# Bias rows on SyncE, an earlier store of the self rows, and owner scatters ahead of bias gathers

## The chip, the cores and the metric

The kernel runs on one core of a Trainium2 chip. Its time is the device time of one execution in microseconds; each version has a median over several. PE is TensorE, DVE is VectorE, ACT is ScalarE, POOL is GpSimd, SP is SyncE, which here only issues DMAs. Lines (L962) are lines of the kernel before.

## What is computed

One layer on 625 nodes of 512 values, in three branches and a last stage:

```
xn = layernorm(x)
x  = x + relu(x_self[node_type] + b_self[node_type] + segment_sum(xr[edge_type, src] + b_rel[edge_type], dst))
       + linear_attention(xn; Wqkv, temperature, Wproj, bproj)
x  = x + switch_ffn(layernorm(x))        # 16 experts, capacity 46, one expert per token
```

Here `xr = xn @ W_rel[r]` for 3 relations and `x_self = xn @ W_self[t]` for 3 node types. There are 10,625 edges. In the last stage a token takes the output of the expert that its logits choose, plus that expert's bias, times its routing probability; a token beyond the capacity keeps its input times that probability.

## The kernel before

**Tiling.** The 625 nodes are 5 tiles of T = 125 rows. Matrices are split in two fp16 parts (hi and lo), and a product is three fp16 matmuls for each of the 4 row blocks of 128 of a weight matrix.

**Order of work.** One list, `TASKS`, is walked by PE, ACT and DVE, each of which does its part of a task in the order of the list; semaphores tie them together. SP and POOL have programs of their own, written out by hand. The list goes: products of attention (k, v, q) and relations (r0, r1, r2), then 7 "self" jobs, and beside these 20 windows ("win", L805), each of which counts the edges of 32 destination rows into `at_sb`. For a window POOL makes five one-hot tiles (`row_onehots`, L695) and DVE the others. The projection (L924, "y") ends this part. Then comes the aggregation ("agg", L962): for each of 5 tiles, 30 matmuls of counts (`at_sb`) by relation products (`xr`). After it are layernorm, logits, routing, the dispatch of tokens to slots (L995), and 16 experts "e0" to "e15" (L1013).

**Bias rows.** `xr` has two rows more than a tile, 125 and 126, which hold the relation biases and the self biases, and row 126 of `at_sb` holds the node types; so the aggregation adds the biases by itself. These rows are written by 15 small DMAs from `brow_hi`, `brow_lo` and `brow` (L732, L734, L737), issued by POOL. The first aggregation matmul waits for all of them (`s_brows`).

**Self rows.** The self products are computed with nodes sorted by type. POOL stores them to a scratch in DRAM (`sorted_y`, L722) and gathers them back in node order by 5 indirect DMAs (L725). DVE waits for these (`s_yback`) at the end of the first aggregated tile (L1447).

**Expert weights.** SP loads every weight matrix into one of three `stage` buffers, in the order of `MATS` (... r2, s0, s1, s2, e0, e1, ...), and waits before each load until the matrix that was in the buffer is used up (L589). Experts e0 to e5 are split in their natural layout (ACT L1072, DVE L1325) and then turned by two DMA transposes each, issued by SP (L564 for hi, L567 for lo). So SP does: transposes of e2, wait until they have landed, load of e5; transposes of e3, wait, load of e6; and so on. Experts from e6 on are turned by PE (L781) out of `stage`, four "turns" each, and copied out by ACT (L1036, hi) and DVE (L1161, lo). The turns of e6 stand in the list after the 2nd to 5th aggregated tile, those of e9 to e15 between the matmuls of e1 to e14. The three PSUM banks `tbank` are used in turn, so a turn on PE waits until the turn or dispatch three before it has been read by ACT and DVE.

**Owners and expert biases.** After the routing POOL gathers each token's expert bias (`bias_tok`, in `xr`, 5 indirect DMAs, L752), scatters for each slot which token owns it (5 indirect DMAs into `owner_scratch`, L757), waits for these, and loads `owner` (L762). DVE scales each pair of experts by `owner` (L1542), first after e1. DVE task "base" (L1522, L1526, one for each tile) adds what is not an expert product; it needs all 5 bias gathers. When all 5 are done SP stores `x_sb` to `out` (L583), and after that POOL adds the experts' rows to `out` by 8 indirect DMAs (L769).

The functions which the diff touches:

## Time and profile before

| | us |
|---|---|
| median of 3 runs | 317.74 (314.63 to 320.73) |
| the profiled execution, its own time | 317.1 |
| its span, first to last instruction | 315.2 |
| PE busy | 266.5 (85%) |
| DVE busy | 215.9 (69%) |
| POOL busy | 160.6 (51%) |
| ACT busy | 122.2 (39%) |
| mean granted TensorE clock | 0.935 of full |

The page puts PE on 58% of the chain that ended last, POOL on 20%, DVE on 6% and DMA on 5%. PE is the busiest engine, and in the page's row of 40 slices (7.9 us each) its busy tenths are 8 or 9 nearly everywhere, with a hole of two slices (2 and 0) from 173 to 189 us, and a slice of 5 from 260 to 268 us. The row PEclk, the clock granted to PE, has 8 and 5 tenths in the two slices of the hole. POOL is busy up to 185 us and mostly idle after it. The row DMA, the mean busy share of the 16 DMA engines, has 9 tenths in both slices of the hole.

### The profile page before, as it was taken

How to read it: one execution, taken by the hardware profiler on the slowest of the kernel's cores; microseconds unless marked ns; L12 is line 12 of the kernel's file. 1: busy time of each engine (PE TensorE's matmuls, PEld its weight loads, DVE VectorE, ACT ScalarE, POOL GpSimd, SP SyncE). 2: the span in 40 equal slices, each digit the busy share in tenths (PEclk: the TensorE clock that was granted, in tenths of full speed). 3: DMA queues.
4: the chain of work that ended last, by engine and by line, in shares of the span. 5: the costliest groups of instructions: out<-in, count | busy, mean ns of one | idle time of the engine just before them, and what ended most of it. 6: DMA issues, size and time to landing. Idle time of an engine off the chain costs nothing.

```text
span 315.2 us, 4384 instructions
## 1 busy us (share of the span) xinstructions
PE 266.5 (85%) x1388; PEld 151.5 (48%) x1388; DVE 215.9 (69%) x519; ACT 122.2 (39%) x202; POOL 160.6 (51%) x214
## 2 busy tenths in 40 slices
PE   0589998999999999999799209999977985999960
PEld 0435556554444455444344104555565554677730
DVE  4745676784998998998754400887878657667860
ACT  1333310534254555644332200442154343566640
POOL 8923590397979998999553940000010850034311
PEclk9979999999999999999899858999975999899995
DMA  6981404159914344074758997399433534198211
GB/s 191 333 165 72 134 11 137 40 170 232 278 26 138 133 132 139 1 137 148 123 195 197 130 256 156 98 124 238 135 133 133 182 117 135 58 304 234 36 19 18
DMA packets 45252, 44.46 MB, mean 141 GB/s; under 512 B 28331, under 2 KB 28489, under 8 KB 45232
## 3 DMA queue, kind: packets, MB, share of 16 engines
q1 hardware_dynamic: 40160, 36.12, 43.2%
q0 software_dynamic: 5072, 8.09, 11.1%
q8 instruction: 11, 0.18, 0.3%
q14 instruction: 9, 0.07, 0.1%
HBM read 33.14 MB, written 5.81 MB: 124 GB/s over the span
## 4 chain that ended last, share of the span: by engine, by line
PE 58%; POOL 20%; issue 6%; DVE 6%; DMA 5%; ACT 1%; POOLq 1%; ACTq 0%
PE mbank L793 25%; PE mbank L962 10%; POOL onehot_l L695 10%; PE tbank L781 8%; PE mbank L1013 7%; PE abank L805 3%; DMA at_sb<-brow 2%; DMA sorted_y_scratch<-xs 2%; PE mbank L879 1%; PE abank L975 1%; POOL owner_scratch L757 1%; POOL xs L725 1%; PE tbank L995 1%; POOL xr L732 1%; POOL xr L752 1%
## 5 line engine op out<-in xcount | busy, mean ns | idle before, releaser
L695 POOL TENSOR_SCALAR onehot_l<-iota_s,wkeys 128x125 f16<-128x125 f16 x85 | 65.5, 788 | 8.9 <-PE abank L805 8.8
L793 PE MATMUL mbank<-whi,xhi 128*128 128x512 f16 (+1 forms) x148 | 56.8, 384 | 0.8 <-POOL tri L654 0.8
L793 PE MATMUL mbank<-whi,xlo 128*128 128x512 f16 (+1 forms) x148 | 56.9, 385 | 0.0
L793 PE MATMUL mbank<-wlo,xhi 128*128 128x512 f16 (+1 forms) x148 | 56.7, 383 | 0.0
L781 PE MATMUL tbank<-ident,stage 128*128 128x128 f32 x224 | 36.9, 298 | 15.2 <-DMA stage<-in_L_mix_Wqkv_dram 10.4
L962 PE MATMUL mbank<-xr,at_sb 126*128 126x512 f16 (+1 forms) x150 | 35.1, 390 | 13.6 <-DMA at_sb<-brow 13.6
L781 PEld LDWEIGHTS tbank<-ident,stage 128*128 128x128 f32 x224 | 30.4, 155 | 23.5 <-issue 16.8
L1301 DVE TENSOR_SCALAR early<-iota_s,wkeys 128x480 f16<-128x480 f16 x100 | 33.2, 395 | 0.2 <-PE abank L805 0.2
L769 POOL DMA_INDIRECT out_dram<-early,owner x8 | 11.8, 1477 | 36.8 <-DVE early L1542 36.2
L962 PEld LDWEIGHTS mbank<-xr,at_sb 126*128 126x128 f16 (+1 forms) x150 | 14.8, 101 | 31.1 <-issue 16.0
L1036 ACT ACTIVATE whi<-tbank 128x512 f16<-128x512 f32 x28 | 16.6, 598 | 21.6 <-PE tbank L781 21.6
L805 PE MATMUL abank<-early,onehot_l 128*128 128x480 f16 x100 | 23.5, 366 | 0.1
L749 POOL MEMSET at_sb<- 32x1024 f16 x1 | 0.9, 946 | 43.7 <-PE mbank L962 43.7
L793 PEld LDWEIGHTS mbank<-whi,xlo 128*128 128x128 f16 (+1 forms) x148 | 14.6, 98 | 17.9 <-issue 0.8
L793 PEld LDWEIGHTS mbank<-whi,xhi 128*128 128x128 f16 (+1 forms) x148 | 14.6, 99 | 16.8 <-POOL tri L654 1.0
L793 PEld LDWEIGHTS mbank<-wlo,xhi 128*128 128x128 f16 (+1 forms) x148 | 14.6, 99 | 16.0 <-issue 0.8
L1161 DVE SCALAR_TENSOR_TENSOR wlo<-tbank,whi 128x512 f16<-128x512 f32 x28 | 18.5, 686 | 3.7 <-ACT whi L1036 3.4
L1534 DVE SCALAR_TENSOR_TENSOR early<-mbank,early 48x512 f32<-48x512 f32 x16 | 10.9, 683 | 12.7 <-ACT early L1136 11.4
L1086 ACT ACTIVATE xr<-mbank 125x512 f16<-125x512 f32 x15 | 9.0, 597 | 23.9 <-PE mbank L793 23.8
L1161 DVE SCALAR_TENSOR_TENSOR xlo<-tbank,xhi 128x500 f16<-128x500 f32 (+1 forms) x18 | 12.0, 676 | 8.7 <-ACT xhi L1039 8.2
L1110 ACT ACTIVATE at_sb<-abank 126x480 f16<-126x480 f32 x20 | 11.4, 568 | 14.5 <-PE abank L805 14.5
L995 PE MATMUL tbank<-early 125*128 125x384 f16 x80 | 15.7, 339 | 1.5 <-issue 0.6
(248 smaller groups left out, 488.1 us busy)
## 6 DMA issues: line engine op xcount, KB each, us to landing
stage<-in_L_ffn_expert_w_dram SPq DMA_DIRECT2D x16, 1024.0 KB, 5.5
stage<-in_L_gnn_W_rel_dram SPq DMA_DIRECT2D x3, 1024.0 KB, 5.6
stage<-in_L_gnn_W_self_dram SPq DMA_DIRECT2D x3, 1024.0 KB, 6.6
stage<-in_L_mix_Wqkv_dram SPq DMA_DIRECT2D x2, 1024.0 KB, 13.4
x_sb<-in_x_dram SPq DMA_DIRECT2D x5, 224.0 KB
xs<-sorted_x_scratch POOLq DMA_DIRECT2D x1, 1120.0 KB, 8.9
sorted_y_scratch<-xs POOLq DMA_DIRECT2D x1, 1120.0 KB, 5.6
out_dram<-x_sb SPq DMA_DIRECT2D x1, 1120.0 KB
```

What stands on the lines that cost most here:

```text
L695: last = nc.gpsimd.tensor_scalar(onehot_l[:, w % NL, j, 0:T], iota_s[:, 0:T], wkeys[:, w, 0, j:j + 1], None, ALU.is_equal)
L769: pool.indirect_dma_start(out, bass.IndirectOffsetOnAxis(ap=owner[0:HALF + CS, i, 0:1].bitcast(U32), axis=0), yexp[0:HALF + CS, i % NY, :] ...
L781: last = nc.tensor.transpose(tr.bank(task)[:, i, 0:n], chunk, ident[0:n, 0:n])
L793: last = nc.tensor.matmul(bank, lhs, rhs[:, kc, :], start=first, stop=(kc == KC - 1 and n == 2))
L805: last = nc.tensor.matmul(window_bank(b), onehot_l[:, l, j, :], onehot_h[:, o, j, :], start=(first and j == 0), stop=(final and j == J - 1 ...
L962: last = nc.tensor.matmul(mr.bank(u)[:], at_sb[0:held, n, t * P:(t + 1) * P], xr[0:held, part, n, :], start=(n == 0 and part == 0), stop=( ...
L995: last = nc.tensor.matmul(slots_in(task), xf[0:T, part, t, kc * P:(kc + 1) * P], slot_of[0:T, t, half * EH * CS:(half + 1) * EH * CS], sta ...
L1013: last = nc.tensor.matmul(mr.bank(u)[0:HALF + CS, :].rearrange("p (f r) -> p f r", r=P), bT[:, i, e, 0:HALF + CS], rows, start=(i == 0 and ...
L1036: ins = nc.scalar.activation(hi_of(task[1])[:, :, i * P:(i + 1) * P], bank[:], ACT.Copy, scale=WS)
L1110: nc.scalar.activation(window_rows(i), window_bank(i % 2)[0:T + 1, :].rearrange("p (s r d) -> p s r d", s=NT, r=R), ACT.Copy).then_inc(s_a ...
L1161: V.scalar_tensor_tensor(out=low, in0=tr.bank(task)[:, :, 0:low.shape[2]], scalar=scale, in1=high, op0=ALU.mult, op1=ALU.subtract).then_in ...
L1301: last = V.tensor_scalar(onehot_h[:, o, j, :], iota_s[:, 0:HW], float(shift), codes[:, j], ALU.add, ALU.is_equal)
```

## The change

It moves instructions; it adds and removes none of the arithmetic.

1. The 15 bias and type rows are issued by SP, just before the load of s2 (the third W_self), instead of by POOL after the gathers of the self rows. SP waits there for semaphores of the split biases, type rows, stored keys, window limits and bproj.
2. POOL waits for the last self job and stores `sorted_y` before the one-hots of window 18 (`w == NW - 2`), instead of after those of window 19.
3. After the routing POOL scatters the owners first, then gathers the biases of tiles 0 and 1, then waits for the scatters, loads `owner`, and gathers the biases of tiles 2 to 4.
4. The "base" tasks stand one expert later: tiles 0 and 1 after e1, 2 and 3 after e2, tile 4 after e3 (before: e0, e1, e2).

```diff
@@ -299,7 +299,7 @@
             other = turns(f"e{later}")[(1 - e % 2) * 2:][:2] if 1 <= e and later < EX else []
             other = other + beside[e + 1:e + 2]
             TASKS += weave(expert(e), other)
-            TASKS += [("base", t) for t in range(NT) if t // 2 == e]
+            TASKS += [("base", t) for t in range(NT) if 1 + t // 2 == e]
 
 
         class Ring:
@@ -577,6 +577,20 @@
                         tr.wait_filled(sp, ("turn", old, KC - 1))
                     else:
                         sp.wait_ge(s_dlo, DIRECT.index(("direct", old, 1)) + 1)
+                if m == "s2":
+                    sp.wait_ge(s_blo, 1)
+                    for part, rows in enumerate((brow_hi, brow_lo)):
+                        for r in range(R):
+                            sp.dma_start(xr[T:T + 1, part, r * NT:(r + 1) * NT, :],
+                                         rows[r:r + 1, :].unsqueeze(1).to_broadcast([1, NT, D])).then_inc(s_brows, 16)
+                            sp.dma_start(xr[T + 1:T + 2, part, r * NT, :], rows[R + r:R + r + 1, :])\
+                              .then_inc(s_brows, 16)
+                    sp.wait_ge(s_types, 1)
+                    sp.wait_ge(s_bproj, NT)
+                    sp.wait_ge(s_lim, 1)
+                    sp.wait_ge(s_kst, 64)
+                    for r in range(NTY):
+                        sp.dma_start(at_sb[T + 1:T + 2, r * NT, :], type_of[r:r + 1, :]).then_inc(s_brows, 16)
                 if m == f"e{EX - 3}":
                     sp.wait_ge(s_base, NT)
                     for a, b in ((0, EVEN), (EVEN, T)):
@@ -714,27 +728,18 @@
             for g in range(NW // WGROUP - 2, NW // WGROUP):
                 pool.wait_ge(s_wk[g], 16 * WGROUP)
                 for w in range(g * WGROUP, (g + 1) * WGROUP):
+                    if w == NW - 2:
+                        mr.wait_emptied(pool, ("self", NT - 1))
+                        mr.wait_emptied(pool, ("self", JOBS - 1))
+                        for a, b in ((0, EVEN), (EVEN, T)):
+                            pool.dma_start(tiled(sorted_y, a, b), xs[a:b, :, :]).then_inc(s_ysort, 16)
                     row_onehots(w)
 
-            mr.wait_emptied(pool, ("self", NT - 1))
-            mr.wait_emptied(pool, ("self", JOBS - 1))
-            for a, b in ((0, EVEN), (EVEN, T)):
-                pool.dma_start(tiled(sorted_y, a, b), xs[a:b, :, :]).then_inc(s_ysort, 16)
             pool.wait_ge(s_ysort, 32)
             for t in range(NT):
                 pool.indirect_dma_start(xs[:, t, :], None, sorted_y,
                                         bass.IndirectOffsetOnAxis(ap=rank[:, t:t + 1].bitcast(U32), axis=0),
                                         bounds_check=N - 1, oob_is_err=False).then_inc(s_yback, 16)
-
-            pool.wait_ge(s_blo, 1)
-            for part, rows in enumerate((brow_hi, brow_lo)):
-                for r in range(R):
-                    pool.dma_start(xr[T:T + 1, part, r * NT:(r + 1) * NT, :],
-                                   rows[r:r + 1, :].unsqueeze(1).to_broadcast([1, NT, D])).then_inc(s_brows, 16)
-                    pool.dma_start(xr[T + 1:T + 2, part, r * NT, :], rows[R + r:R + r + 1, :]).then_inc(s_brows, 16)
-            pool.wait_ge(s_types, 1)
-            for r in range(NTY):
-                pool.dma_start(at_sb[T + 1:T + 2, r * NT, :], type_of[r:r + 1, :]).then_inc(s_brows, 16)
 
             link(nc.gpsimd.memset(token[:], 0.0))
             nc.gpsimd.memset(slots[:], 2 * OOB)
@@ -745,21 +750,29 @@
             pool.dma_start(owner_dram.rearrange("(i p) c -> p i c", p=P), nobody[:].bitcast(F32))\
                 .then_inc(s_init, 16)
             pool.wait_ge(s_init, 16)
+            def scatter_owners(a, b):
+
+                for t in range(a, b):
+                    pool.indirect_dma_start(owner_dram,
+                                            bass.IndirectOffsetOnAxis(ap=slots[:, 0, t:t + 1].bitcast(U32), axis=0),
+                                            token[:, t, :], None, bounds_check=NBT * P - 1, oob_is_err=False)\
+                        .then_inc(s_scat, 16)
+
+            def gather_biases(a, b):
+
+                for t in range(a, b):
+                    pool.indirect_dma_start(bias_tok[:, t, :], None, expert_b,
+                                            bass.IndirectOffsetOnAxis(ap=slots[:, 1, t:t + 1].bitcast(U32), axis=0),
+                                            bounds_check=EX - 1, oob_is_err=False).then_inc(s_bt, 16)
+
             mr.wait_filled(pool, ("agg", NT - 1))
             nc.gpsimd.memset(bT[96:P, :, :, CS:HALF], 0.0).then_inc(s_const, 1)
             pool.wait_ge(s_slot, len(BATCHES))
-            for t in range(NT):
-                pool.indirect_dma_start(bias_tok[:, t, :], None, expert_b,
-                                        bass.IndirectOffsetOnAxis(ap=slots[:, 1, t:t + 1].bitcast(U32), axis=0),
-                                        bounds_check=EX - 1, oob_is_err=False).then_inc(s_bt, 16)
-
-            for t in range(NT):
-                pool.indirect_dma_start(owner_dram,
-                                        bass.IndirectOffsetOnAxis(ap=slots[:, 0, t:t + 1].bitcast(U32), axis=0),
-                                        token[:, t, :], None, bounds_check=NBT * P - 1, oob_is_err=False)\
-                    .then_inc(s_scat, 16)
+            scatter_owners(0, NT)
+            gather_biases(0, 2)
             pool.wait_ge(s_scat, 16 * NT)
             pool.dma_start(owner[:], owner_dram.rearrange("(i p) c -> p i c", p=P)).then_inc(s_own, 16)
+            gather_biases(2, NT)
             pool.wait_ge(s_own, 16)
 
             for i in range(NBT):
```

On POOL, the stretch from the one-hots of window 18 on, of the kernel before and then of the changed one (`early` is a large buffer, `sorted_y_scratch` the DRAM scratch):

```order
L695 TENSOR_SCALAR onehot_l<-iota_s,wkeys 128x125 [waits onehots_free]
L695 TENSOR_SCALAR onehot_l<-iota_s,wkeys 128x125 x4
L722 DMA sorted_y_scratch<-xs 112x5x512 [waits prod_dve,prod_act]
L722 DMA sorted_y_scratch<-xs 13x5x512
L725 DMA xs<-sorted_y_scratch,rank 128x512 [waits self_terms_stored]
L725 DMA xs<-sorted_y_scratch,rank 128x512 x4
L732 DMA xr<-brow_hi 1x5x512 [waits bias_lo]
L734 DMA xr<-brow_hi 1x16x32
```

```order
L735 DMA sorted_y_scratch<-xs 112x5x512 [waits prod_dve,prod_act]
L735 DMA sorted_y_scratch<-xs 13x5x512
L709 TENSOR_SCALAR onehot_l<-iota_s,wkeys 128x125 [waits onehots_free]
L709 TENSOR_SCALAR onehot_l<-iota_s,wkeys 128x125 x4
L709 TENSOR_SCALAR onehot_l<-iota_s,wkeys 128x125 [waits onehots_free]
L709 TENSOR_SCALAR onehot_l<-iota_s,wkeys 128x125 x4
L740 DMA xs<-sorted_y_scratch,rank 128x512 [waits self_terms_stored]
L740 DMA xs<-sorted_y_scratch,rank 128x512 x4
L744 MEMSET token 128x10
```

The store now stands ahead of the one-hots of windows 18 and 19, the gathers right behind them, and the bias rows are gone from POOL.

On DVE, from e0 to e2, before and then changed (L1534 and L1547 add up an expert's output, L1542 and L1555 scale a pair by `owner`, L1161 and L1174 are the lo part of a turn, the two `x_sb` rows are one base task):

```order
L1534 SCALAR_TENSOR_TENSOR early<-mbank,early 48x512
L1522 SCALAR_TENSOR_TENSOR x_sb<-xs,rt,x_sb 125x512
L1526 SCALAR_TENSOR_TENSOR x_sb<-xr,rt,x_sb 125x512
L1522 SCALAR_TENSOR_TENSOR x_sb<-xs,rt,x_sb 125x512
L1526 SCALAR_TENSOR_TENSOR x_sb<-xr,rt,x_sb 125x512
L1161 SCALAR_TENSOR_TENSOR wlo<-tbank,whi 128x4x128 x2
L1534 SCALAR_TENSOR_TENSOR early<-mbank,early 48x512
L1542 TENSOR_SCALAR early<-early,owner 112x512
```

```order
L1547 SCALAR_TENSOR_TENSOR early<-mbank,early 48x512
L1174 SCALAR_TENSOR_TENSOR wlo<-tbank,whi 128x4x128 x2
L1547 SCALAR_TENSOR_TENSOR early<-mbank,early 48x512
L1555 TENSOR_SCALAR early<-early,owner 112x512
L1535 SCALAR_TENSOR_TENSOR x_sb<-xs,rt,x_sb 125x512
L1539 SCALAR_TENSOR_TENSOR x_sb<-xr,rt,x_sb 125x512
L1535 SCALAR_TENSOR_TENSOR x_sb<-xs,rt,x_sb 125x512
L1539 SCALAR_TENSOR_TENSOR x_sb<-xr,rt,x_sb 125x512
L1174 SCALAR_TENSOR_TENSOR wlo<-tbank,whi 128x4x128 x2
```

The first four base instructions moved from before the turns of e9 and the pair's scaling to behind them.

## Rows read from the trace of the kernel before

**Rows 1.** Chain that ended last, in order of time: start us, us, what

```profile
183.12 5.91 DMA at_sb<-brow
```

**Rows 2.** Timeline of PE, 105 to 245 us: start, us, engine, line, operation, tiles

```profile
189.27 13.22 PE L962 MATMUL mbank<-xr,at_sb 127*128 127x512 f16 x54 [13.63 <-DMA at_sb<-brow]
...
204.06 0.60 PE L781 MATMUL tbank<-ident,stage 128*128 128x128 f32 x4
...
205.29 5.35 PE L962 MATMUL mbank<-xr,at_sb 127*128 127x512 f16 x24
```

**Rows 3.** Timeline of POOL, 120 to 240 us

```profile
159.30 3.03 POOL L695 TENSOR_SCALAR onehot_l<-iota_s,wkeys 128x125 f16<-128x125 f16 x5 [5.30 <-PE abank L805]
162.28 1.57 POOL L722 DMA_DIRECT2D sorted_y_scratch<-xs  x2
169.67 1.12 POOL L725 DMA_INDIRECT xs<-sorted_y_scratch,rank  x1 [5.82 <-DMA sorted_y_scratch<-xs]
...
176.04 0.59 POOL L732 DMA_DIRECT2D xr<-brow_hi  x1
```

**Rows 4.** Timeline of DVE, 140 to 230 us

```profile
151.59 0.75 DVE L1337 SCALAR_TENSOR_TENSOR xs<-mbank,jmask,xs 125x512 f32 x1
```

**Rows 5.** Timeline of SP's DMA queue, 60 to 230 us

```profile
168.03 3.12 SPq L564 DMA_TRANSPOSE whi<-natural_hi  x1
...
181.93 0.37 SPq L589 DMA_DIRECT2D stage<-in_L_ffn_expert_w_dram  x1
182.39 5.59 SPq L564 DMA_TRANSPOSE whi<-natural_hi  x1
...
193.73 0.37 SPq L589 DMA_DIRECT2D stage<-in_L_ffn_expert_w_dram  x1
...
210.60 4.94 SPq L564 DMA_TRANSPOSE early<-natural_hi  x1
...
219.96 7.95 SPq L589 DMA_DIRECT2D stage<-in_L_ffn_expert_w_dram  x2
```

**Rows 6.** Timeline of ACT, 84 to 215 us

```profile
114.91 1.05 ACT L1063 ACTIVATE whi<-stage 128x1024 f16<-128x1024 f32 x1
...
174.15 2.00 ACT L1072 ACTIVATE natural_hi<-stage 128x1024 f16<-128x1024 f32 x2 [2.40 <-DMA whi<-natural_hi]
```

**Rows 7.** DMA issues on the page: tiles, queue, count, KB each, median us to landing

```profile
stage<-in_L_ffn_expert_w_dram SPq DMA_DIRECT2D x16, 1024.0 KB, 5.5
```

**Rows 8.** Instructions on `stage`, 85 to 230 us: ns min/median/max, first and last start

```profile
L589 SPq DMA_DIRECT2D stage<-in_L_gnn_W_self_dram x1: 367/367/367, 96.3 to 96.3; - x1
```

**Rows 9.** Stretches: length, busy us of PE, PEld, DVE, ACT, POOL, clock, DMA share, GB/s

```profile
175.00:180.00 5.00, 0.64 (x3) 0.10 (x1) 3.05 (x3) 1.15 (x2) 4.96 (x9) 0.85 1.29 113
```

**Rows 10.** Timeline of POOL, 228 to 316 us

```profile
244.22 1.10 POOL L752 DMA_INDIRECT xr<-in_L_ffn_expert_b_dram,slots  x1 [14.34 <-DVE slots L1514]
...
249.78 1.00 POOL L752 DMA_INDIRECT xr<-in_L_ffn_expert_b_dram,slots  x1 [0.30 <-issue]
...
256.30 1.54 POOL L757 DMA_INDIRECT owner_scratch<-token,slots  x1 [0.30 <-issue]
259.84 0.94 POOL L762 DMA_DIRECT2D owner<-owner_scratch  x1 [1.99 <-DMA owner_scratch<-token,slots]
280.82 1.56 POOL L769 DMA_INDIRECT out_dram<-early,owner  x1 [20.05 <-DVE early L1542]
```

**Rows 11.** Timeline of DVE, 228 to 316 us

```profile
262.62 0.48 DVE L1542 TENSOR_SCALAR early<-early,owner 112x512 f32<-112x512 f32 x1 [1.49 <-DMA owner<-owner_scratch]
...
288.75 0.68 DVE L1534 SCALAR_TENSOR_TENSOR early<-mbank,early 48x512 f32<-48x512 f32 x1 [1.17 <-DMA out_dram<-early,owner]
```

**Rows 12.** Timeline of PE, 236 to 316 us

```profile
259.97 0.63 PE L781 MATMUL tbank<-ident,stage 128*128 128x128 f32 x4 [1.14 <-DVE wlo L1161]
...
266.75 0.67 PE L781 MATMUL tbank<-ident,stage 128*128 128x128 f32 x4 [3.17 <-DVE wlo L1161]
...
275.29 0.60 PE L781 MATMUL tbank<-ident,stage 128*128 128x128 f32 x4
```

## The prediction, made before the changed kernel ran

> **What bounds the kernel now.** I read the page first: PE is busy 85% of the span, so what matters is where PE stands still. The list of costly groups has one such place, 13.6 us ahead of L962, "DMA at_sb<-brow". The timeline of PE gives it a place: the last projection matmul ends at 189.27 - 13.63 = 175.64 us, and the aggregation starts at 189.27 [rows 2]. The chain of waits says what ended it: the last bias row took 5.91 us to land, from 183.12 [rows 1]. The timeline of POOL says why so late: the one-hots of window 19 run from 159.30, then the store of the self rows (162.28), 5.82 us of waiting until it has landed, 5 gathers from 169.67 to 176.04 (1.27 us each), and only then the bias rows [rows 3]. The rows' contents are split long before; only POOL's order holds them back. I then read SP's queue, because PE uses expert weights right behind the gap [rows 5], and last the timelines of the tail [rows 10 to 12], where PE stands still 1.14 and 3.17 us [rows 12].
>
> **Part 1, bias rows on SP.** The wait of 13.63 us goes, unless another cause stands behind it. Between 175.64 and 189.27 nothing else that the first aggregation matmuls need is late: the window copies and banks are done when the projection is. PE was also slowed by the gap: the 54 matmuls behind it took 13.22 us, while 24 at full clock take 5.35 with a tail of 0.15, so 54 would take 11.7 [rows 2]. The granted clock is 0.85 in the stretch from 175 us, between the levels 2.4 and 1.2 GHz [rows 9]. So PE could be up to 13.63 + 1.5 = 15.1 us earlier at its first turn of e6, which would start at 204.06 - 15.1 = 188.9 instead of 204.06 [rows 2].
>
> What the rows are moved past: SP issues 15 DMAs before the load of s2, which it issued at 96.3 [rows 8]. On POOL these 15 took (183.12 - 176.04)/14 = 0.51 us each [rows 1, 3]; at that price the load is 7.6 us later, 103.9, and with a landing of 5.5 us, that of a load of the same size [rows 7], it is there at 109.4. Its first reader is the second to last split on ACT, which I take to be the one at 114.91 [rows 6]. So 5.5 us of cover are left, 0.37 us a row; what a row costs beyond that would go on the path fifteenfold. The load of e0 behind it waits for a split too and is used later. Cost: 0, bounds 0 and 3 us. On PE's side the waits that SP adds (keys stored, limits, types, bproj) are ones that ACT has passed before its first window copy; none is open at 96 us. The rows' own landing (5.91) is off the path by 70 us.
>
> The Trainium skill, "DMA: Bandwidth & Descriptors", section "Issuing engines are not separate DMA queues", speaks against this part: whichever engine starts a DMA, the same 16 DMA engines carry it, and another issuer saves only the time of issuing. By that page alone the part would be worth the 15 issues, 7.6 us by the row above, and the sum would be 317.1 - 7.6 = 309.5. The trace does not bear that reading out here, since the rows are issued 80 us earlier and not only elsewhere.
>
> **Part 2, the store two windows sooner.** The last self job is written by DVE at 151.59 + 0.75 = 152.3 [rows 4]. POOL is through with window 17 by then (it ends window 18 at 159.30 - 5.30 = 154.0, a window taking 3 to 4 us) [rows 3]. So POOL stands still about 2 us, issues the store (1.57), and makes the one-hots of window 18 at 154 to 158. Behind that waits only window 19, which cannot start before 159.30, since it waits for PE. So the order costs POOL nothing; if the cover went, window 18 would be up to 4 us late, and PE has windows 16 and 17 and the projection's matmuls between to do first. The store lands by about 160 and the gathers start behind window 19, at 162.6 instead of 169.67: 7 us sooner. They must be there before DVE closes the first aggregated tile. PE now ends that tile 30 matmuls after 175.64, at 182.1. With the old order the gathers would end their issue at 176.04 and, with 5 to 10 us to land, could have held DVE at 181 to 186. Now they are issued by 169 and landed by 172 to 179. So part 2 gives nothing by itself but protects part 1.
>
> **What is late next.** The first turn of e6 needs e6 in `stage`, and SP loads e6 only after e3 has been transposed, which comes after e2. Before: transposes of e2 from 168.03, load of e5 at 181.93 (13.9 us later), transposes of e3 from 182.39, load of e6 at 193.73 (11.3 us later) [rows 5]; landed 5.5 us later, at 199.2 [rows 7]. PE asks at 188.9. So if SP's chain did not move, PE would gain only 204.06 - 199.2 = 4.8 us. Why was it slow? The same work for e5 took 219.96 - 210.60 = 9.4 us, with a load in flight beside it [rows 5]. The pairs of e2 and e3 ran beside the store, the gathers and the bias rows, at a DMA share of 1.29 in 175 to 180 us [rows 9]. In the changed kernel the store has landed before 168, the gathers have been issued by 169, and there are no bias rows. The start of e2 at 168.03 stays (it waits for splits on ACT and DVE beside the projection). I take e5's price for both: e2 done at 177.4, e3 from 177.9 (its hi part is ready at 174.15 + 2.00 = 176.2 [rows 6]) to 187.3, the load of e6 at 187.3, landed at 192.8. Bounds: 188.9 (no wait) and 199.2 (nothing gained). I choose e5's because it is the nearest row with a load beside it. That is a stall of 3.9 us, and the gain at that point is 204.06 - 192.8 = 11.3 us. The stall lets the clock fall again; I price that as after the gap before, 1.5 us. **Net 9.8 us.** The loads of e7 and e8 hang on the same chain, but PE wants them only after all five tiles, so I take them as covered.
>
> **Parts 3 and 4, the tail, on the old time axis.** POOL starts at 244.22 in both. Before, the fifth scatter starts at 256.30 and `owner` is loaded 3.54 us later, at 259.84, and used 2.78 us after that, at 262.62, where DVE had waited 1.49 us [rows 10, 11]. Now the fifth scatter starts at 249.78 [rows 10], so the scatters are done at 253.3, two bias gathers end at about 253.4, and `owner` is there at 253.7 + 2.8 = 256.5. The other three gathers start by 257.5 and land at about 261. DVE's base tasks for tiles 0 and 1 leave e0's place, so the lo parts of e9's turns come 3 us sooner, and PE's stall of 1.14 goes: first turn of e2 at 258.8. DVE then does e1, scaling without a wait (260.3), and base 0 and 1 with a wait of a few tenths for the last bias gather, to 263.4; the next lo part is out at 264.1. PE would like e3's first turn at 258.8 + 3.6 = 262.4 (the distance in [rows 12] less the stall, 6.78 - 3.17), and gets it at 264.2 instead of 266.75. Next come base 2 and 3 after e2, 3.0 us that before lay after e1: lo part out at 269.1, e4's first turn at 269.2 (a stall of 1.4). Base 4 after e3: lo part at 273.1, e5's first turn at 273.2 instead of 275.29 [rows 12]: 2.1 us. From there one thing is given back: the store of `out` now waits for base 4 (272.4) and is about 1 us sooner, not 2.1, so the first addition to `out`, 280.82 before, comes at 279.9, and the buffer for which DVE waited at 288.75 (1.17 us) [rows 11] is free at 287.8 while DVE wants it at 285.5. That wait of 2.3 us delays lo parts of turns and costs PE about 0.5. **Net 1.6 us**; bounds 0 (the stalls only change place) and 4.3 (both stalls go, 1.14 + 3.17).
>
> **Sum.** 317.1 (profiled execution, 315.2 of it the span) - 9.8 - 1.6 = **305.7 us**. The execution lies 0.6 us under the median of the runs, 317.74, so the sum stands for the median too, within the runs' own spread of 3 us to each side.
>
> **Rivals.**
> A, e6 late by 2 to 6 us (the sum above): 302.5 to 309.
> B, e6 not late. SP's chain becomes quicker than e5's pair was, as no load and no gather is beside it. Gain 15.1 + 1.6: 300.4. For it: the high DMA share is gone [rows 9]. Against it: both pairs together would have to take 188.9 - 5.5 - 168.03 - 0.5 = 14.9 us, 7.4 each, and no pair in the rows with a load beside it does.
> C, SP's chain does not move, because the transposes of e2 are slow for themselves or the gathers, issued 162.6 to 169, still run beside them. Gain 4.8 - 1.5 + 1.6: 312.2, within 2%. Against it: e5's 9.4 us beside a load.
> By the same page and section of the Trainium skill named above, the moved store and gathers still interleave with SP's DMAs, and only their time is another; that would favour C. The trace agrees in so far as DMA engines were 1.29 busy where three of these streams met [rows 9]; what the share is without them it does not show.
> D, slower: the 15 rows hold up s2. Had SP to spend more than (114.91 - 5.5 - 96.3)/15 = 0.87 us on each, the second half of s2 would be split late, and self jobs, windows and everything behind them would be late by the excess. To come out slower by 2% the gain of 11.4 and 6.4 more must be lost, 17.8 us, so about 2.1 us a row. At 5.91 us each, landing and all, it would be 75 us, 380. For it: a row lies in one partition, and no row of the trace shows SP with such a shape. Against it: SP does not wait for landings.
> E, the first gap does not close, since a wait hidden under the bias rows takes its place: 317.1 - 1.6 = 315.5, the change doesn't do what it says.
>
> **Chances.** A 0.66, B 0.14, C 0.11, E 0.05, D 0.04. About 2% (6.4 us) can be told from no change, so under 311.4 is faster: A, B and a little of C, 0.83. Same: most of C and E, 0.13. Slower: D, 0.04. The range is 300.0 to 311.0: it holds A with its bounds, most of B, and stops short of C.
>
> **What would show it.** Right: in the changed trace PE's idle time ahead of L976 (the aggregation) is under 1 us; the store's issue at about 152, the gathers' first at about 162.6; load of e6 at about 187, and a stall of PE of 2 to 6 us at e6's first turn; no wait of DVE for `owner`; idle time of PE between e1 and e5 spread over two or three stalls of under 2 us. Wrong: a wait of DVE for the gathers at L1460, load of e6 later than 191 or earlier than 183, SP's load of s2 after 109, or a fall of the clock in e3 to e5 that eats the 2.1 us.

## The result, and the profile after

| | before | changed |
|---|---|---|
| median of 20 runs each | 315.49 us (312.95 to 321.17) | 311.46 us (309.87 to 313.8) |
| ratio to before | | 0.9895, 95% interval 0.9866 to 0.9924 |
| profiled execution, its own time | 317.1 us | 310.19 us |
| its span | 315.2 us | 308.5 us |
| mean granted TensorE clock | 0.935 | 0.952 |

The change is worth 1%, 3.3 to 4.0 us, where 11.4 had been forecast; 311.46 lies 0.5 us above the range given and within 2% of before. The two profiled executions differ by 6.7 us of span, more than the medians do: the one of before lay 1.6 us above its median of 20, the changed one 1.3 us under its own. So the traces show where time moves, and the amounts are taken from the medians. Every ratio here and below leaves out executions more than 1.5% above the fastest of the same kernel, which the medians include, so a ratio is not the quotient of the medians beside it.

The page of the changed kernel (lines are now 13 or 14 higher than in the rows of before), its first lines and the group of TensorE's turns (busy, mean ns of one, idle time just before, and what ended most of it; the idle time of this group was 15.2 us before):

```profile
span 308.5 us, 4387 instructions
PE 268.7 (87%) x1388; PEld 151.5 (49%) x1388; DVE 217.0 (70%) x519; ACT 122.3 (40%) x202; POOL 152.2 (49%) x199
PEclk9999999999999999999999998599995899899996
...
L794 PE MATMUL tbank<-ident,stage 128*128 128x128 f32 x224 | 36.7, 295 | 21.3 <-DMA stage<-in_L_mix_Wqkv_dram 10.1
L975 PE MATMUL mbank<-xr,at_sb 126*128 126x512 f16 (+1 forms) x150 | 35.4, 392 | 0.0
```

The aggregation (L975) has no idle time ahead of it any more. The clock has still two falls to 5 tenths, one behind the other; the first has only moved. TensorE's timeline (start, us, operation, tiles, in brackets the idle time before and what ended it) says where:

```profile
174.38 11.84 PE L975 MATMUL mbank<-xr,at_sb 127*128 127x512 f16 x54
...
194.35 1.11 PE L794 MATMUL tbank<-ident,stage 128*128 128x128 f32 x4 [6.41 <-DMA stage<-in_L_ffn_expert_w_dram]
...
196.80 7.01 PE L975 MATMUL mbank<-xr,at_sb 127*128 127x512 f16 x24
...
205.37 0.60 PE L794 MATMUL tbank<-ident,stage 128*128 128x128 f32 x4
...
260.28 0.63 PE L794 MATMUL tbank<-ident,stage 128*128 128x128 f32 x4 [3.94 <-DVE wlo L1174]
...
269.22 0.63 PE L794 MATMUL tbank<-ident,stage 128*128 128x128 f32 x4 [0.24 <-DVE wlo L1174]
```

The aggregation starts at 174.38 instead of 189.27 and its first 54 matmuls take 11.84 us instead of 13.22 [rows 2]. Then TensorE waits 6.41 us for e6's weights, and the 24 matmuls behind the wait take 7.01 us instead of the 5.35 of [rows 2]: 1.7 us of lower clock (the granted clock was 0.66 of full in the wait, 0.76 from 196.80 to 203.80, and 1.00 from 206.60 on). The first turn of e6 is 9.7 us sooner (204.06 before), the second only 6.8, as this row of the kernel before says, timeline of TensorE:

```profile
212.20 0.60 PE L781 MATMUL tbank<-ident,stage 128*128 128x128 f32 x4
```

SyncE's queue in the changed kernel, the rows first, then the chain that ends in e6's load:

```profile
97.16 0.84 SPq L584 DMA_DIRECT2D xr<-brow_hi  x1
98.04 0.56 SPq L586 DMA_DIRECT2D xr<-brow_hi  x1
...
105.15 1.76 SPq L593 DMA_DIRECT2D at_sb<-brow  x3
106.95 0.59 SPq L603 DMA_DIRECT2D stage<-in_L_gnn_W_self_dram  x1
...
166.93 3.70 SPq L564 DMA_TRANSPOSE whi<-natural_hi  x1
...
177.59 0.37 SPq L603 DMA_DIRECT2D stage<-in_L_ffn_expert_w_dram  x1
178.06 5.35 SPq L564 DMA_TRANSPOSE whi<-natural_hi  x1
...
187.82 0.37 SPq L603 DMA_DIRECT2D stage<-in_L_ffn_expert_w_dram  x1
```

The 15 rows took 9.75 us, 0.65 each, and s2's load was issued at 106.95 instead of 96.3 [rows 8], with no wait on TensorE for it. e6's load went out at 187.82 (193.73 before [rows 5]) and its weights were there at 194.35, 6.5 us later.

GpSimd, first beside the windows, then in the tail:

```profile
153.80 1.57 POOL L735 DMA_DIRECT2D sorted_y_scratch<-xs  x2 [3.91 <-DVE xs L1350]
155.41 5.79 POOL L709 TENSOR_SCALAR onehot_l<-iota_s,wkeys 128x125 f16<-128x125 f16 x10
162.88 1.15 POOL L740 DMA_INDIRECT xs<-sorted_y_scratch,rank  x1 [1.68 <-DMA sorted_y_scratch<-xs]
...
222.11 0.95 POOL L769 MEMSET at_sb<- 32x1024 f16 x1 [49.40 <-PE mbank L975]
...
236.62 1.05 POOL L756 DMA_INDIRECT owner_scratch<-token,slots  x1 [13.57 <-DVE slots L1527]
...
242.10 0.97 POOL L756 DMA_INDIRECT owner_scratch<-token,slots  x1 [0.30 <-issue]
...
249.34 0.94 POOL L774 DMA_DIRECT2D owner<-owner_scratch  x1 [3.59 <-DMA owner_scratch<-token,slots]
```

The fifth scatter starts at 242.10 and `owner` is loaded 7.24 us later; before it was 3.54 (256.30 to 259.84 [rows 10]). Between them SyncE sent a load of 1 MB, and another right behind the last bias gather (which starts at 253.24); VectorE then waits for the gathers, at L1539. SyncE's queue, then VectorE:

```profile
242.39 0.37 SPq L603 DMA_DIRECT2D stage<-in_L_ffn_expert_w_dram  x1
...
254.25 0.37 SPq L603 DMA_DIRECT2D stage<-in_L_ffn_expert_w_dram  x1
```

```profile
257.33 0.75 DVE L1539 SCALAR_TENSOR_TENSOR x_sb<-xr,rt,x_sb 125x512 f32<-125x512 f32 x1 [2.16 <-DMA xr<-in_L_ffn_expert_b_dram,slots]
...
283.28 0.68 DVE L1547 SCALAR_TENSOR_TENSOR early<-mbank,early 48x512 f32<-48x512 f32 x1 [1.74 <-DMA out_dram<-early,owner]
```

The kernel before had already shown where a load stands at this time, timeline of SyncE's queue:

```profile
248.30 0.37 SPq L589 DMA_DIRECT2D stage<-in_L_ffn_expert_w_dram  x1
```

There the fifth scatter came 8.0 us after this load (256.30 [rows 10]). With the scatters in the place of the gathers it comes at 249.78, 1.5 us after it.

One segment table splits the 6.7 us of span, by the same GpSimd instruction in both traces (memset behind the aggregation, and the first indirect DMA behind the routing, 244.22 in [rows 10]; the memset of before, row below, started at 228.94):

```profile
228.94 0.95 POOL L749 MEMSET at_sb<- 32x1024 f16 x1 [43.66 <-PE mbank L962]
```

| stretch | before | changed | gain |
|---|---|---|---|
| start to memset (head) | 228.94 | 222.11 | 6.8 (forecast 9.8) |
| memset to first indirect DMA (routing) | 15.28 | 14.51 | 0.8 (forecast 0) |
| from there to the end (tail) | 71.0 | 71.9 | -0.9 (forecast +1.6) |

Other traces bear out the head. The stretch up to the memset was 226.9 to 228.9 us in four traces with rows and store as before, and 221.7 to 223.3 in five with both moved and e6's turns where they were.

### The profile page after: what moved, and what is told of

Read it like the earlier page. It is cut to its first block, busy times and chain, and to the rows that moved or that the text cites. A ratio compares the mean times of both kernels' runs of the same rounds, so it can differ in the third digit from the quotient of the medians.

```text
span 308.5 us, 4387 instructions
## 1 busy us (share of the span) xinstructions
PE 268.7 (87%) x1388; PEld 151.5 (49%) x1388; DVE 217.0 (70%) x519; ACT 122.3 (40%) x202; POOL 152.2 (49%) x199
## 4 chain that ended last, share of the span: by engine, by line
PE 62%; DVE 15%; POOL 8%; issue 5%; DMA 5%; ACT 2%; SPq 1%; POOLq 1%; DVEq 0%; ACTq 0%
PE mbank L806 26%; PE mbank L975 9%; PE tbank L794 7%; PE mbank L1026 6%; PE abank L818 5%; PE mbank L937 4%; DVE early L1314 3%; DMA stage<-in_L_ffn_expert_w_dram 2%; PE mbank L892 2%; DMA wlo<-stage 1%; DMA xr<-in_L_ffn_expert_b_dram,slots 1%; POOL owner_scratch L756 1%; DVE stage L1338 1%; PE tbank L1008 1%; POOL xr L764 1%
## 5 line engine op out<-in xcount | busy, mean ns | idle before, releaser
L709 POOL TENSOR_SCALAR onehot_l<-iota_s,wkeys 128x125 f16<-128x125 f16 x85 | 63.4, 763 | 3.6 <-PE abank L818 3.4
L794 PEld LDWEIGHTS tbank<-ident,stage 128*128 128x128 f32 x224 | 29.7, 153 | 30.4 <-issue 15.8
L975 PE MATMUL mbank<-xr,at_sb 126*128 126x512 f16 (+1 forms) x150 | 35.4, 392 | 0.0
L1314 DVE TENSOR_SCALAR early<-iota_s,wkeys 128x480 f16<-128x480 f16 x100 | 34.3, 407 | 0.0
L975 PEld LDWEIGHTS mbank<-xr,at_sb 126*128 126x128 f16 (+1 forms) x150 | 15.1, 103 | 17.4 <-issue 2.2
L1174 DVE SCALAR_TENSOR_TENSOR wlo<-tbank,whi 128x512 f16<-128x512 f32 x28 | 18.5, 686 | 4.2 <-ACT whi L1049 3.8
L1174 DVE SCALAR_TENSOR_TENSOR xlo<-tbank,xhi 128x500 f16<-128x500 f32 (+1 forms) x18 | 12.0, 678 | 13.4 <-ACT xhi L1052 8.9
L1547 DVE SCALAR_TENSOR_TENSOR early<-mbank,early 48x512 f32<-48x512 f32 x16 | 10.9, 682 | 11.7 <-ACT early L1149 10.0
L1008 PE MATMUL tbank<-early 125*128 125x384 f16 x80 | 18.2, 378 | 0.8 <-issue 0.6
L1123 ACT ACTIVATE at_sb<-abank 126x480 f16<-126x480 f32 x20 | 11.4, 568 | 14.5 <-PE abank L818 14.5
```

What stands on the lines that cost most here:

```text
L709: last = nc.gpsimd.tensor_scalar(onehot_l[:, w % NL, j, 0:T], iota_s[:, 0:T], wkeys[:, w, 0, j:j + 1], None, ALU.is_equal)
L794: last = nc.tensor.transpose(tr.bank(task)[:, i, 0:n], chunk, ident[0:n, 0:n])
L975: last = nc.tensor.matmul(mr.bank(u)[:], at_sb[0:held, n, t * P:(t + 1) * P], xr[0:held, part, n, :], start=(n == 0 and part == 0), stop=( ...
L1008: last = nc.tensor.matmul(slots_in(task), xf[0:T, part, t, kc * P:(kc + 1) * P], slot_of[0:T, t, half * EH * CS:(half + 1) * EH * CS], sta ...
L1174: V.scalar_tensor_tensor(out=low, in0=tr.bank(task)[:, :, 0:low.shape[2]], scalar=scale, in1=high, op0=ALU.mult, op1=ALU.subtract).then_in ...
L1314: last = V.tensor_scalar(onehot_h[:, o, j, :], iota_s[:, 0:HW], float(shift), codes[:, j], ALU.add, ALU.is_equal)
```

## The experiments

The theory was: **H**, TensorE's gap is closed, and e6's weights are late next, since SyncE's transposes of e2 and e3 and the load behind them set their arrival; **K**, the tail loses what it was to gain because the small transfers of GpSimd now lie beside SyncE's 1 MB loads for e11 and e12. The rivals were: the rows on SyncE delay something (**R**); the base tasks' new place costs by itself (**B**); the kernel before has the same loss in its tail (**S**). Each ratio is to the kernel before on the same chip. Rows of the table with the same median of before share a chip; ratios with different ones come from different chips.

| kernel | median us (n) | before (n) | ratio, 95% |
|---|---|---|---|
| kernel before again | 320.59 (1) | 317.03 (17) | |
| rows on SyncE alone | 313.06 (6) | 317.03 | none: one execution left |
| early store alone | 310.05 (12) | 317.03 | 0.9751, 0.9649 to 0.9853 |
| rows and store | 309.24 (6) | 317.03 | 0.9861, 0.9796 to 0.9926 |
| the whole change again | 312.64 (12) | 315.06 (23) | 0.9942, 0.9908 to 0.9977 |
| tail parts alone | 319.88 (6) | 315.06 | 1.0132, 1.0083 to 1.0182 |
| base tasks later alone | 319.46 (12) | 315.06 | 1.0069, 1.0014 to 1.0125 |
| whole change, e6's turns later | 307.26 (6) | 315.06 | 0.9752, 0.9695 to 0.9808 |
| rows, store, turns later, old tail | 302.30 (6) | 315.89 (11) | 0.9573, 0.9522 to 0.9624 |
| the same, two bias gathers sooner | 301.59 (6) | 315.89 | 0.9548, 0.9499 to 0.9597 |
| the same, rows on GpSimd | 305.29 (6) | 315.89 | 0.9664, 0.9602 to 0.9727 |
| whole change, loads held | 306.79 (6) | 315.89 | 0.9735, 0.9687 to 0.9783 |
| two gathers sooner, loads held | 304.96 (4) | 315.19 (7) | 0.9639, 0.9556 to 0.9721 |
| whole change, turns later, loads held | 303.37 (4) | 315.19 | 0.9617, 0.9528 to 0.9706 |
| early store alone, again | 310.88 (4) | 315.19 | 0.9851, 0.9766 to 0.9936 |
| rows and store, again | 308.81 (4) | 315.19 | 0.9791, 0.9696 to 0.9887 |

### The kernel before, once more

No edit.

> The kernel before once more, for a second trace. Theory S (the profiled execution of before, 317.1 us against a median of 315.5 over 20 runs, was a slow one): a span near 312.5 to 313.5, with the first turn of e6 at 201 to 203 instead of 204.06 or a tail shorter than 71.0 us. Rival R (that execution was typical, and the changed kernel's profiled one, 310.2 against 311.5, a quick one): span near 315, first turn of e6 at 204.

Measured 320.59 us, span 318.7, above both forecasts. Its tail differs from that of [rows 10 to 12]. Timeline of SyncE's queue, of GpSimd and of TensorE:

```profile
260.30 0.37 SPq L589 DMA_DIRECT2D stage<-in_L_ffn_expert_w_dram  x1
```

```profile
260.58 0.93 POOL L762 DMA_DIRECT2D owner<-owner_scratch  x1 [3.93 <-DMA owner_scratch<-token,slots]
```

```profile
270.28 1.09 PE L781 MATMUL tbank<-ident,stage 128*128 128x128 f32 x4 [7.89 <-DVE wlo L1161]
```

Here e12's load goes out 0.28 us ahead of the load of `owner`, which lands 5.5 us later. In the profile of before e12's load went 1.7 us behind it (261.50), and it landed in 2.8. Another 1.9 us are lost ahead of that: the fifth scatter (255.11) and the load of `owner` are 5.47 us apart instead of 3.54, though e11's load had gone out 8.0 us before that scatter in both. What held these scatters no trace shows. Together TensorE stands still 7.89 us instead of 3.17 [rows 12]. So a collision of the kind of K can fall on the kernel before as well; it is at most a part of why its executions spread, and it speaks for S in part.

### Rows on SyncE alone

```diff
+                if m == "s2":   # 15 rows on SyncE, as in the change
-            pool.wait_ge(s_blo, 1)   # and off GpSimd; store and tail as before
```

> The bias and type rows alone on SP; store, owners and base as before. Theory Q (the queue of expert weights on SP bounds, not the bias rows): PE starts the aggregation at about 176, waits at the first turn of e6, whose load stands in SP's queue at 188 to 193 because the gathers still run beside the transposes of e2; ratio to before 0.990 to 0.998. Rival B (the bias rows were the bound, the turn's wait is a side matter): ratio 0.98 or less, near that of rows and store together.

313.06 us against 317.03, 4.0 us less by the medians. Timeline of SyncE's queue, then of TensorE:

```profile
195.75 0.37 SPq L603 DMA_DIRECT2D stage<-in_L_ffn_expert_w_dram  x1
```

```profile
202.03 1.11 PE L785 MATMUL tbank<-ident,stage 128*128 128x128 f32 x4 [11.30 <-DMA stage<-in_L_ffn_expert_w_dram]
```

The gap is gone and comes back as a wait of 11.30 us at e6's first turn: e6's load goes out at 195.75, as late as before (193.73 [rows 5]), because store and gathers still lie beside the transposes. That is rival C of the prediction, in the kernel that lacks part 2. VectorE also waits 5.57 us for the gathers of the self rows, until 184.39, and TensorE 1.54 us behind it. That is the wait from which part 2 was to protect part 1; the kernels with the early store do not have it.

### The early store alone

```diff
+                    if w == NW - 2:   # the store of sorted_y here, as in the change
-            mr.wait_emptied(pool, ("self", NT - 1))   # and not behind window 19
```

> The store of the self rows two windows sooner alone; rows stay on POOL behind the gathers. Theory Q: the rows are issued about 7 us sooner (169 to 176) and land at 182, the first turn of e6 comes at 194 to 197, where the load of e6 lets it come in any case; so this alone gives nearly all that rows and store give together, ratio 0.985 to 0.992. Rival B: 7 us of the gap of 13.6 go, and rows and store together give 7 us more than this.

Ratio 0.9751, and on a second chip, beside the next kernel:

> The early store alone, rows on GpSimd, beside the next kernel on the same chip. If the rows on SyncE add nothing while e6's transposes keep their turns, the two ratios agree within 0.5%, about 0.98 both. If a gap of 3.7 us before the aggregation (seen in an earlier profile of this kernel) is dearer than the stall at e6 that takes its place, this one is 1% slower than the next; if the stall is dearer, 1% faster.

Ratio 0.9851. The first is better than its expectation of 0.985 to 0.992. Timeline of TensorE in the first and in the second, and of SyncE's queue in the first:

```profile
178.58 1.86 PE L963 MATMUL mbank<-xr,at_sb 127*128 127x512 f16 x4 [3.70 <-DMA at_sb<-brow]
```

```profile
183.22 13.33 PE L963 MATMUL mbank<-xr,at_sb 127*128 127x512 f16 x54 [8.83 <-DMA at_sb<-brow]
```

```profile
187.62 0.37 SPq L589 DMA_DIRECT2D stage<-in_L_ffn_expert_w_dram  x1
```

With the rows still on GpSimd the gap shrinks from 13.63 to between 3.70 and 8.83 us, since everything behind the store is 7 us sooner on that queue, and e6's load goes out at 187.6 as in the whole change. TensorE does not wait at e6, as it comes there later. The early store alone thus has all of the gain that the whole change has, or more.

### Rows and store, old tail

```diff
-            TASKS += [("base", t) for t in range(NT) if 1 + t // 2 == e]
+            TASKS += [("base", t) for t in range(NT) if t // 2 == e]
-            scatter_owners(0, NT)   # the rest of the tail as before too
```

> Rows on SP and the early store, owners and base as before. Theory T (the owner and base parts cost 1 us in the tail, 71.0 us from POOL's first gather or scatter to the end before, 71.9 after): ratio 0.984 to 0.987, about 1 us under the whole change. Rival N (the tail parts are neutral, the 0.9 us is spread of single executions): 0.9895 as the whole change.

Ratio 0.9861, and on the second chip:

> The early store and the rows on SyncE, the tail as before. The same two readings as for the kernel before it: about 0.98 where the stall at e6 (6.4 to 7.1 us) only takes the place of the gap (3.7 us) and of what the aggregation's later start gave e6's weights; 1% slower than the store alone where it is dearer. Against the whole change (0.990) it prices the two tail parts in place: 0.975 to 0.985 if they cost 1.5 to 5 us.

Ratio 0.9791. The stall at e6 was 7.09 and 7.45 us. Taken together the pairs (0.9751 and 0.9851; 0.9861 and 0.9791) do not tell the rows' part from nothing: the gap of 3.7 to 8.8 us turns into a stall of 7.1 to 7.5. The head took 219.7 and 223.0 us with the store alone, 222.8 and 223.3 with the rows too. Against the whole change (0.9895 and 0.9942) the old tail is 0.3 to 1.5% better, 1 to 5 us.

### The whole change again, and the tail parts alone

Beside it, the diff of parts 3 and 4 alone (rows and store as before).

> The whole change again, beside the others of this batch. Theory O (order of the owner scatters and bias gathers: the scatters, now followed by two gathers on the same queue, take 7.2 us from the start of the fifth to the load of owner, and the last bias gather holds DVE ahead of its base tasks by about 2 us): again 6 to 8 us from the fifth scatter to the load of owner, and a stall of PE of 3 to 4 us at a turn of e10. Rival V (that execution was a chance one, the time of the scatters swings between 3.5 and 5.4 us in executions of either order): 3.5 to 5.5 us.

> Only the owner and base parts of the change; rows and store as before. Theory O: a new wait on the bias gathers in the place of the old one on owner, ratio to before 0.998 to 1.005. Rival (the tail parts gain the 1.6 us that the prediction gave them): 0.995 or less.

The whole change: 0.9942. With the first result, 0.9895, its gain is 0.6 to 1.1%. In its profiled execution the tail was worse than in the first, on VectorE and TensorE:

```profile
260.87 0.75 DVE L1539 SCALAR_TENSOR_TENSOR x_sb<-xr,rt,x_sb 125x512 f32<-125x512 f32 x1 [5.14 <-DMA xr<-in_L_ffn_expert_b_dram,slots]
```

```profile
263.81 1.08 PE L794 MATMUL tbank<-ident,stage 128*128 128x128 f32 x4 [6.93 <-DVE wlo L1174]
```

The tail parts alone cost 1.3% (4.2 us), more than either expectation, and the prediction had forecast a gain of 1.6. The signs are the same: VectorE waited 5.69 us for the bias gathers and TensorE 7.53 us behind it. SyncE's load of e11 had gone out 1.4 us before the fifth scatter (246.23 and 247.66), and `owner` was loaded 6.94 us after that scatter.

### Base tasks later, alone

```diff
-            TASKS += [("base", t) for t in range(NT) if t // 2 == e]
+            TASKS += [("base", t) for t in range(NT) if 1 + t // 2 == e]
```

> Only the base tasks one expert later; the order on POOL as before, so all bias gathers are in long before DVE asks. DVE does the turns of e9 sooner, but waits for owner at e1 as before, at 262.6. Theory O: PE loses its stall of 1.1 us at e2, the stall at e3 stays (it is set by owner plus four base tasks), and the next turns of e10 get one more of about 1.4; ratio 0.998 to 1.003. Rival (the place of the base tasks is what pays or costs in the tail): 0.99 or 1.01.

1.0069 (0.14 to 1.25% slower), 2 us. In its trace TensorE's stalls of the tail come to 2.30, 1.08 and 0.28 us, less in sum than the 1.14 and 3.17 of [rows 12], and the span, 313.4, is shorter than that of before. But the trace is of one of the quick executions: 4 of the 12 took 315.3 to 315.9 us, about what the kernel before takes (315.06), and the other 8 took 318.4 to 322.9. None of these was traced. So B stays open for this kernel: what it costs lies between nothing and all that the tail parts cost, and the profile does not show where. The whole change with the turns later and the loads held, further down, has the base tasks later too, and there they cost nothing that can be measured.

### e6's turns later

```diff
-        beside_turns = {0: 0, 1: 1, 2: 1, 3: 1, 4: 1}
+        beside_turns = {0: 0, 1: 0, 2: 1, 3: 1, 4: 2}
```

on the whole change: the first turn of e6 stands behind the third aggregated tile.

> The whole change, with the four PE turns of e6 one aggregated tile later (0, 0, 1, 1, 2 beside the five tiles instead of 0, 1, 1, 1, 1). Theory Q (PE waits 6.4 to 7.1 us for e6's weights at the first turn and then runs about 1.7 us slower for the fallen clock): the wait goes, the end comes 5 to 8 us sooner than with the whole change, ratio about 0.97. Rival L (something else is late at the same place, e.g. the layernorm of tile 1 or the splits of e5): under 2 us.

0.9752 against 0.9895 and 0.9942 of the whole change: 4.5 to 6 us from one line. The memset behind the aggregation starts at 216.82 instead of 222.11 and 222.75. No wait for the weights is left; at the same place TensorE waits 2.18 us for ScalarE. Timeline of TensorE:

```profile
198.91 1.04 PE L988 MATMUL abank<-swT,early 128*125 128x16 f32 x8 [2.18 <-ACT early L1059]
```

That settles H: the stall at e6 was where the gain of part 1 stayed. The tail of this kernel kept its losses (5.19 us of wait for the gathers, 6.98 on TensorE).

### The same with the old tail

```diff
-            TASKS += [("base", t) for t in range(NT) if 1 + t // 2 == e]
+            TASKS += [("base", t) for t in range(NT) if t // 2 == e]
-            scatter_owners(0, NT)   # gathers, then scatters, as before
```

> Rows, store and e6's turns one tile later, owners and base as before. Theory O (the new tail costs about 4 us): 2 to 4 us faster than the whole change with later turns, which had ratio 0.975, so 0.963 to 0.970. Rival (the tails are worth the same when the rest is quicker): 0.975.

0.9573, better than forecast. Against 0.9752 the tail parts cost 1.8%, 5.6 us.

### Two bias gathers sooner

```diff
-            pool.wait_ge(s_slot, len(BATCHES))
+                if t in (0, 2):
+                    pool.wait_ge(s_slot, 1 + t // 2)
```

on the kernel before this one: the gathers of tiles 0 and 1 go as soon as the first batch of slots is there.

> Rows and store as in the change, e6's turns one tile later, owners and base as before but the bias gathers of tiles 0 and 1 issued as soon as their slots are known (after the last aggregated tile), ahead of the last routing step. Theory O (in the tail POOL's ten indirect DMAs, 13 us of issuing, are the bound): the scatters start 2.6 us sooner after the routing, owner is there 2.6 us sooner, PE's stall of 3 us at the turn of e10 falls under 1; ratio 0.965 to 0.972. Rival (PE or DVE bound the tail without it): as c4, the same kernel without this.

0.9548, 0.7 us under the one before it and within its interval: the 2.6 us hoped for were not there, and what bounds the tail instead was not looked into. It is the fastest median of all, 14.3 us under the kernel before; beside it, 0.9573 is the same.

### The same, rows on GpSimd

```diff
-                if m == "s2":   # rows back from SyncE
+            pool.wait_ge(s_blo, 1)   # to GpSimd, behind the gathers
```

> As c1_early_gathers, but the bias rows stay on POOL behind the gathers. Theory Q (moving the rows to SP pays nothing only as long as PE waits for e6 anyway): with e6's turns later, PE's gap of 3.7 us ahead of the aggregation and its slow clock behind count, so this is 3 to 5 us slower than c1. Rival (the rows' place pays nothing in any case, since the self rows' gathers or the weights bound): within 1.5 us of c1.

0.9664 against 0.9548: with e6's turns out of the way, the rows on SyncE are worth 1.2%, 3.7 us. The head took 220.75 us, against 216.94 with the rows on SyncE in the kernel two before; the trace of the kernel just before has 220.46, in an execution 3.5 us above its median. Timeline of TensorE with the rows on GpSimd:

```profile
181.10 13.16 PE L964 MATMUL mbank<-xr,at_sb 127*128 127x512 f16 x54 [8.05 <-DMA at_sb<-brow]
```

R falls: in every kernel with the rows on SyncE the aggregation starts at 172.8 to 176.3 us without a wait, where the kernel before had ended its projection at 175.64.

### Loads held

```diff
+                if m == "e11":
+                    sp.wait_ge(s_scat, 16 * NT)
+                if m == "e12":
+                    sp.wait_ge(s_bt, 16 * NT)
```

on the whole change: SyncE keeps e11's load back until the scatters have landed, and e12's until the gathers have.

> The whole change, with SP holding the load of e11 until the owner scatters have landed and that of e12 until the bias gathers have. Theory K (the small transfers of the tail are late because a 1 MB load lies beside them: e11's load was issued at 242.4 to 243.0, 0.3 us after the fifth scatter's start, and e12's at 254.3 to 254.8, right behind the last gather): the scatters land within 4 us of the fifth's start, the last bias gather within 4 us of its issue, DVE's wait for it falls from 5.1 (2.2 in one execution) to under 1.5, the end comes 3 to 5 us sooner than with the whole change. Rival H (scatters and gathers on POOL's queue hold up one another, whatever SP does): 7 us from fifth scatter to owner's load stays, and the time is that of the whole change.

0.9735 against 0.9895 and 0.9942 for the whole change: 5 to 6.5 us, by adding two waits. Timeline of GpSimd, of SyncE's queue (e11's load, the first of the two, starts at 244.28) and of VectorE:

```profile
241.72 0.97 POOL L760 DMA_INDIRECT owner_scratch<-token,slots  x1 [0.30 <-issue]
...
245.39 0.95 POOL L778 DMA_DIRECT2D owner<-owner_scratch  x1
```

```profile
244.28 10.26 SPq L607 DMA_DIRECT2D stage<-in_L_ffn_expert_w_dram  x2
```

```profile
254.21 0.75 DVE L1543 SCALAR_TENSOR_TENSOR x_sb<-xr,rt,x_sb 125x512 f32<-125x512 f32 x1 [0.61 <-DMA xr<-in_L_ffn_expert_b_dram,slots]
```

SyncE's hold ended at 244.28, so the scatters had landed 2.6 us behind the start of the fifth, ahead of the load of `owner` that came 3.7 us behind it; in the whole change these 3.7 us were 7.24. GpSimd did not wait at all, though the gathers stand behind the scatters on its queue as before, and VectorE's wait fell to 0.61. The last gather landed only 4.9 us after its start (249.31), more than the 4 expected. The collision is moved, not gone: e11's load now lies beside the load of `owner`, which took 7.0 us instead of 2.8, but nothing waited for it.

That is the prediction's own picture of the tail, which only holds with the loads out of the way. The tail, from the first indirect DMA behind the routing to the end, took 71.9, 75.8, 75.1 and 73.7 us in the four traces of the new order without a hold, 68.8 and 69.5 with it, and 69.0 to 72.4 in eight with the old order; only the kernel before, once more, took 75.7 with that order. K is shown. The Trainium skill, "DMA: Bandwidth & Descriptors", section "Issuing engines are not separate DMA queues", says that DMAs of different issuing engines run on the same 16 DMA engines and interleave; the trace agrees, 7.24 us beside SyncE's load and at most 3.7 without it.

Two more, for what the hold and the turns make together, and for the hold on the old tail:

> The whole change, with e6's transposes at turns 0,0,1,1,2 and SyncE holding e11's load until the owner scatters have landed and e12's until the bias gathers have. If e6's late weights (6.4 us) and the collision in the tail (about 5 us) are all that the change lost, no stall at e6, a wait for the bias gathers under 1 us, and about 300 to 303 us, a ratio of 0.95 to 0.96, as the version with the old tail has. If the tail parts cost something else too, it stays at 305 or more (0.965 and up).

> Rows on SyncE, store early, e6's transposes at turns 0,0,1,1,2, the tail as before with the first two bias gathers moved ahead, and now SyncE holds e11's 1 MB load until the owner scatters have landed and e12's until the bias gathers have. If the collision with these loads costs time in the old tail too, the owner table's wait (1.3 us in the same kernel without the hold) and the stall of TensorE before e11 (1.1 and 1.8 us) shrink by 1 to 2 us and the ratio to the kernel before is about 0.95. If the hold makes e12's weights late instead, a stall of TensorE on the weights' tile shows up behind 270 us and the ratio is 0.96 or more.

The whole change with both edits: 0.9617, 303.37 us, no stall at e6, no wait for the gathers. With the turns later the hold thus won 1.3% (0.9752 without it). It stands beside 0.9573 for the old tail: with the collision gone, the new tail costs nothing that can be measured, and gains nothing either. On the old tail the hold gave 0.9639 beside 0.9548 without it: no gain, a loss if anything. In its trace the scatters are through 2.6 us behind the start of the fifth, and `owner` is loaded after 2.7 us instead of 3.87. But e11's load, let go at that moment, now lies beside the load of `owner`, which takes 5.7 us instead of 2.8. So the hold gives back more than it wins where nothing of the old tail had met the loads, which fits the loss, though no run isolates it.

## Why the prediction was wrong, point by point

- **Gap ahead of the aggregation**: right. Gone whole, and the 54 matmuls at 11.84 us as worked out (11.7).
- **Rows past s2's load cost nothing**: right in the outcome; a row cost 0.65 us on SyncE, not 0.51, so the load went at 106.95 and not 103.9, inside its cover. Named as a sign of trouble was a load after 109.
- **Early store**: its times right (153.80 and 162.88 against 152 and 162.6; VectorE did not wait for the gathers). The step "part 2 gives nothing by itself but protects part 1" was wrong in its first half; the protection is real (5.57 us of VectorE's time in the kernel with the rows alone). Alone part 2 had 1.5 to 2.5%, all the gain of the whole. What it does was in the text, as the reason why SyncE's transposes would get quicker, but the time was credited to part 1.
- **e6 late next**: the mechanism was right and the time of its load too (187.82, forecast 187.3). The mis-sized terms are the landing, 6.5 us (to 194.35) against 5.5 from [rows 7], and TensorE's asking, 1 us sooner than forecast (187.9 against 188.9), so the stall was 6.41 us and not 3.9; in other executions of rows and store together 6.8 to 7.5. The clock behind the stall was mis-sized too: forecast were 1.5 us, measured 2.9 (9.7 us gained at the first turn, 6.8 at the second), of which 1.7 are in the 24 matmuls and the rest in the slow matmuls ahead of them. So the head gained 6.8 in this pair and not 9.8.
- **Tail**: the step that failed is "the scatters are done at 253.3", that is 3.54 us after the fifth, and with it "a wait of a few tenths for the last bias gather". The durations had been read where e11's load had gone out 8.0 us ahead and e12's came 1.7 us behind the load of `owner`. Moved 6.5 us sooner, the scatters met e11's load and the gathers e12's: 6.5 to 7.8 us in four traces, and waits of VectorE of 2.2 to 5.7. The text asked nowhere what SyncE sends at these times. Measured price of the tail parts: 4.2 us (alone), 5.6 (with the turns later), 5.0 to 6.5 won back by the hold; forecast was a gain of 1.6, and its bounds of 0 to 4.3 left no room for a loss. How the price divides between parts 3 and 4 is open, since the base tasks alone were traced in one of their quick executions only.
- **The sum**: 11.4 forecast. 3.0 are lost in the head and 2.5 in the tail of the profiled pair, 0.8 were found in the routing: 6.7 of span. Executions with larger stalls bring the gain down to the 3 to 4 us of the medians; the second trace of the changed kernel, with 7.09 us at e6 and 6.93 in the tail, has a span of 313.1. The sum also started from an execution of 317.1 us, and the kernel before has its median of 20 at 315.49. So 4.0 of 11.4 us came, 7.4 too few, though 311.46 lies only 5.8 above the 305.7 forecast.
- **Rivals**: A's stall of 2 to 6 us was overrun slightly (6.4 to 7.5); D and E did not come; C is what happens without part 2. None of them priced a loss in the tail.

## What to carry to other kernels

A duration of a small DMA is a duration beside what else was in flight: before moving it, look up what the other queues issue in the new stretch, or hold a large load for the few microseconds that a chain of small transfers needs (this won 5 us or more where they met, and nothing on the old tail, where they did not). When a gap closes, its neighbour's supply sets the time: compare the arrival of the next operands with the new time of asking, and move the consumer in the list if it need not stand there (one line gave 4.5 to 6 us here, about as much as the early store alone). And test the parts of a joint change apart: here one part carried the gain, one was neutral until something else was repaired, and two together were a loss.

## What the runs showed of the hardware

- Where SyncE issued a 1 MB load between 1.5 us before and 0.3 us after the start of the fifth owner scatter, the five scatters were through 6.5 to 7.8 us after that start (four traces); with the load held back, after 2.6 (three traces). Where the load had gone out 4.7 us or more ahead, `owner` could be loaded 2.7 to 3.9 us after the start of the fifth in nine traces, and 5.4 and 5.5 in two, for which no trace shows a cause.
- The load of `owner` (8 KB) took 5.5 to 7.0 us in four traces where a 1 MB load had gone out 0.1 to 1.1 us ahead of it, and 2.8 where the load came 1.7 us behind. The last bias gather took 6.3 to 6.5 us in three traces where a 1 MB load started within 0.5 us of its start, and 4.1 where it started 1.0 us behind.
- SyncE issued a DMA of one row in one partition in 0.51 us, or 0.68 where the row is broadcast to five tiles (medians); GpSimd took 0.51 and 0.52 for the same.
